# Eight-stage transformer kernel: first-batch feed-forward products inside the attention's last frame, block reciprocals on VectorE, a dealt-out weight rounding, three-operand scale steps

**Profiler page.** One profiled execution on the slowest core, in us unless ns is written; L12 is line 12 of the kernel. 1 busy time (PEld: TensorE's weight loads), 2 busy tenths in 40 slices (PEclk: granted clock), 3 DMA queues, 4 the chain that ended last, 5 costly groups with the idle time before them and its releaser, 6 DMA issues.

```text
span 2063.6 us, 33125 instructions
## 1 busy us (share of the span) xinstructions
PE 1811.4 (88%) x11885; PEld 815.9 (40%) x11885; DVE 1298.7 (63%) x3442; ACT 1043.0 (51%) x1768; POOL 709.3 (34%) x796
## 2 busy tenths in 40 slices
PE   4898888667669999988999999999999958999998
PEld 1233333234434444444445443333223234444443
DVE  3777777469867877761101114999899546666663
ACT  1566666522216666653322321888888834444432
POOL 4376676545522233201111102222223036444420
PEclk9899999777859999998999997999999978999999
DMA  6354222000033224400000020333222010000000
GB/s 132 98 140 95 63 63 63 1 17 1 0 101 85 63 63 103 84 2 3 0 0 1 0 57 6 98 81 70 63 63 63 2 51 1 6 6 6 6 11 11
DMA packets 67963, 91.68 MB, mean 44 GB/s; under 512 B 10924, under 2 KB 61340, under 8 KB 62924
## 3 DMA queue, kind: packets, MB, share of 16 engines
q1 hardware_dynamic: 66072, 89.04, 18.0%
q10 hardware_dynamic: 1728, 0.53, 0.2%
HBM read 49.30 MB, written 39.85 MB: 43 GB/s over the span
## 4 chain that ended last, share of the span: by engine, by line
PE 55%; issue 6%; DVE 4%; ACT 4%; DMA 2%; SPq 1%; POOL 1%; DVEq 0%; ACTq 0%; POOLq 0%
PE ps L1435 5%; PE ps L412 5%; PE ps L1447 5%; PE ps L2878 4%; PE ps L386 3%; PE ps L1412 3%; PE ps L370 3%; PE ps L2148 3%; PE ps L398 3%; PE ps L2150 2%; PE ps L2166 2%; PE ps L354 2%; PE ps L332 2%; DMA Qst<-mT 2%; ACT Pr L593 2%
## 5 line engine op out<-in xcount | busy, mean ns | idle before, releaser
L702 DVE TENSOR_REDUCE mx<-ps 128x1 f32<-128x512 f32 (+3 forms) x1024 | 534.3, 583 | 111.1 <-PE ps L354 82.6
L600 ACT ACTIVATE Pr<-ps 128x1024 f32<-128x1024 f32 (+3 forms) x512 | 348.0, 707 | 184.7 <-PE ps L337 95.9
L593 ACT ACTIVATE Pr<-ps 128x512 f32<-128x512 f32 x512 | 275.4, 601 | 44.9 <-PE ps L386 38.1
L354 PE MATMUL ps<-Kst,Qst 63*128 63x512 bf16 (+3 forms) x1024 | 223.2, 317 | 57.3 <-DVE mx L702 29.2
L698 DVE CUSTOM_DVE_ANT_0 vs<-ps,cT 128x512 f32<-128x512 f32 (+3 forms) x512 | 225.9, 488 | 63.2 <-PE ps L354 59.9
L332 PE MATMUL ps<-Qst,Kst 64*128 64x512 bf16 (+3 forms) x1024 | 223.4, 312 | 20.0 <-ACT Pr L600 8.3
L2906 POOL TENSOR_TENSOR ve<-mv,eps 128x4 f32<-128x4 f32 x41 | 8.3, 201 | 591.6 <-DVE mv L2895 591.6
L370 PE MATMUL ps<-Pr,V 128*32 128x512 f32 (+3 forms) x2048 | 198.4, 460 | 6.4 <-ACT ctxU L606 2.9
L398 PE MATMUL ps<-Kst,Qst 63*128 63x512 bf16 x512 | 172.5, 403 | 5.5 <-DVE mx L702 3.3
L412 PE MATMUL ps<-Pr,V 128*32 128x256 f32 x2048 | 164.6, 394 | 8.6 <-ACT ctxU L606 7.7
L386 PE MATMUL ps<-Qst,Kst 64*128 64x512 bf16 x512 | 157.2, 387 | 10.1 <-DMA Qst<-mT 5.8
(11 more groups left out here) (340 smaller groups left out, 3277.9 us busy)
## 6 DMA issues: line engine op xcount, KB each, us to landing
Qst<-parts_scratch SPq DMA_DIRECT2D x48, 384.0 KB, 6.3
Kst<-parts_scratch SPq DMA_DIRECT2D x48, 384.0 KB, 8.4
parts_scratch<-qpart SPq DMA_DIRECT2D x24, 384.0 KB, 2.7
parts_scratch<-kpart SPq DMA_DIRECT2D x24, 384.0 KB, 3.3
parts_scratch<-qpart SPq DMA_DIRECT2D x24, 256.0 KB, 2.9
parts_scratch<-kpart SPq DMA_DIRECT2D x24, 256.0 KB, 3.3
parts_scratch<-qpart SPq DMA_DIRECT2D x24, 128.0 KB, 2.8
parts_scratch<-kpart SPq DMA_DIRECT2D x24, 128.0 KB, 3.3
```

Of the source, the lines that this page charges most:

```text
L354: mm = pe.matmul(ps[:, 4 + a, lo:lo + W], k.Qst[rows, n.par, pair, P * it:P * it + P], k.Kst[rows, n.par, pair, 0:W], start=True, stop=True)
L593: act.activation(k.Pr[:, g % 2, 2 * (j // 2) + 1 - j % 2, :], ps[:, self.bank_t(b, g, j), :], ACT.Exp).then_inc(self.s_exp.sem, 1)
L600: act.activation(k.Pr[:, g % 2, 2 * tile:2 * tile + 2, 0:W], ps[:, 2 * tile:2 * tile + 2, 0:W], ACT.Exp).then_inc(self.s_exp.sem, 1)
L702: dve.tensor_reduce(k.mx[:, half, at:at + 1], ps[:, bank, lo:lo + W], AX_X, ALU.max, negate=True).then_inc(self.s_max.sem, 1)
```

**Old kernel.**

| | before |
|---|---|
| device time, median of three | 2067.47 us |
| the profiled execution: time, span | 2065.46 us, 2063.6 us |
| mean granted TensorE clock | 0.935 |
| PE, DVE, ACT, POOL busy | 88%, 63%, 51%, 34% of the span |
| block attention ends (last add to X) | 419.79 us |
| ALiBi attention's transpose behind its last add to X | 945.58 us |
| first hidden product of the ternary stage | 958.37 us |
| power of -1 on GpSimd | 32 times, 2907 ns each |

**Computes.**

```python
x = x + _L0_attn_ref(_layernorm(x), ...)   # 16 heads of 8; scores outside the causal 32-blocks are 0, not masked out
x = x + _L0_ffn_ref(_layernorm(x), ...)
x = x + _L1_attn_ref(_layernorm(x), ...)   # causal, ALiBi bias
x = x + _L1_ffn_ref(_layernorm(x), ...)
...
def fp4_quant_dequant(x):                  # blocks of 16 along the last dimension
    scale = jnp.max(jnp.abs(xb), axis=-1, keepdims=True) / 6.0
    scale = jnp.maximum(scale, jnp.float32(1e-12))
    xn = xb / scale
    idx = jnp.searchsorted(_MID, jnp.abs(xn))
    q = _GRID[idx] * jnp.sign(xn) * scale
def _L0_ffn_ref(x, w_gate, w_up, w_down):  # 128 -> 352 -> 128, x, h and the weights quantized
    h = jax.nn.silu(fp4_linear(x, w_gate)) * fp4_linear(x, w_up)
    return fp4_linear(h, w_down)
def _L1_ffn_ref(x, ...):                   # 128 -> 512 -> 512 -> 512 -> 128, weights of -1, 0, 1
    h = jax.nn.silu(_tlin(x, w1_w, w1_s)) * _tlin(x, w2_w, w2_s)
    h = jax.nn.gelu(_tlin(h, h1_w, h1_s), approximate=False)
    h = jax.nn.gelu(_tlin(h, h2_w, h2_s), approximate=False)
    return _tlin(h, w3_w, w3_s)
```

**Patch.**

- The four gate and up products of batch 0, their Silu and their products are moved for the FP4 stage into slots 8 to 13 of the block attention's last frame, and for the ternary stage into slots 4 to 12 of the ALiBi attention's last frame, together with the normalization and transposes of batches 0 and 1.
- The block attention's power of -1 on GpSimd becomes an add and a reciprocal on VectorE, in slots 2, 6, 10 and 14; the terms that don't depend on the context are computed for eight heads at a time.
- The FP4 weights' rounding, four operations on 128x1152, is taken out of one slot of frame NB - 1 and dealt to slots 2, 4, 8 and 10 of frame NB - 2.
- Two scale steps of each quantizer become three-operand instructions.
- In the FP4 stage GpSimd scales the next x before the hidden values.

```diff
@@ -750,6 +750,18 @@
             dve.wait_ge(self.s_rec.sem, self.s_rec.at(b, q + 1))
             dve.tensor_tensor(out, num, k.rec[:, :, :].unsqueeze(3).broadcast_to([P, NT, 4, DH]), ALU.mult)\
                .then_inc(self.s_ctx.sem, 1)
+
+        def inverse(b, q):
+
+            half, w = divmod(q, 2)
+            den = k.cT[:, q % 2, :].rearrange("p (t a c) -> p t a c", t=NT, a=4)[:, :, :, DH]
+            dve.wait_ge(self.s_cT_sb.sem, self.s_cT_sb.at(b, q + 1))
+            dve.wait_ge(self.s_part.sem, self.s_part.at(b, 3 * half + 1))
+            dve.tensor_tensor(k.dn2[:, :, :], k.dn[:, half, :, 4 * w:4 * w + 4], den, ALU.add)\
+               .then_inc(self.s_inverse.sem, 1)
+            dve.wait_ge(self.s_inverse.sem, self.s_inverse.at(b, 2 * q + 1))
+            dve.wait_ge(self.s_ctx.sem, self.s_ctx.at(b, q))
+            dve.reciprocal(k.rec[:, :, :], k.dn2[:, :, :]).then_inc(self.s_inverse.sem, 1)
 
         def frame(f):
...
@@ -769,6 +781,10 @@
                     dve.wait_ge(self.s_split.sem, self.s_split.at(nxt, 4))
                     dve.wait_ge(self.s_k_out.sem, self.s_k_out.at(f))
                     split(nxt, k.kf[:, :], k.kpart, 4)
+                if self.kind == "block" and s in (2, 6, 10) and prev.valid():
+                    inverse(prev, 1 + s // 4)
+                if self.kind == "block" and s == 14 and f.valid():
+                    inverse(f, 0)
                 if s == 1 and prev.valid():
                     context(prev, 1)
...
@@ -821,33 +837,33 @@
             pool.wait_ge(self.s_split.sem, self.s_split.at(n, at + 3))
             step(part[:, 2, :], k.rest[:, :], part[:, 1, :], ALU.subtract)
 
+        def later_terms(b, half):
+
+            E = k.E[:, b.par, half, :].rearrange("p (h t) -> p t h", t=NT)
+            heads = slice(8 * half, 8 * half + 8)
+            vs = k.vs[:, b.par, :].rearrange("p (t h d) -> p t h d", t=NT, h=H)[:, :, heads, :]
+            pool.wait_ge(self.s_E.sem, self.s_E.at(b, 1 + half))
+            pool.wait_ge(self.s_vs.sem, self.s_vs.at(b))
+            pool.wait_ge(self.s_ctx.sem, self.s_ctx.at(b.plus(-1), 2 * half + 2))
+            pool.tensor_tensor(k.dn[:, half], E, k.nlater[:, :].unsqueeze(2).broadcast_to([P, NT, 8]), ALU.mult)\
+                .then_inc(self.s_part.sem, 1)
+            pool.tensor_tensor(k.nm[:, half], vs, E.unsqueeze(3).broadcast_to([P, NT, 8, DH]), ALU.mult)\
+                .then_inc(self.s_part.sem, 1)
+
         def context(b, q):
 
-            quad = k.cT[:, q % 2, :].rearrange("p (t a c) -> p t a c", t=NT, a=4)
+            num = k.cT[:, q % 2, :].rearrange("p (t a c) -> p t a c", t=NT, a=4)[:, :, :, 0:DH]
             out = k.ctx_rows[:, :].rearrange("p (t h d) -> p t h d", t=NT, h=H)[:, :, 4 * q:4 * q + 4, :]
-            num, den = quad[:, :, :, 0:DH], quad[:, :, :, DH]
-            w = 4 * (q % 2)
-            E = k.E[:, b.par, q // 2, :].rearrange("p (h t) -> p t h", t=NT)[:, :, w:w + 4]
-            vs = k.vs[:, b.par, :].rearrange("p (t h d) -> p t h d", t=NT, h=H)[:, :, 4 * q:4 * q + 4, :]
-            pool.wait_ge(self.s_E.sem, self.s_E.at(b, 1 + q // 2))
-            pool.wait_ge(self.s_vs.sem, self.s_vs.at(b))
-            pool.wait_ge(self.s_part.sem, self.s_part.at(b, 5 * q))
-            pool.tensor_tensor(k.dn[:, :, :], E, k.nlater[:, :].unsqueeze(2).broadcast_to([P, NT, 4]), ALU.mult)\
-                .then_inc(self.s_part.sem, 1)
-            pool.tensor_tensor(k.nm[:, :, :, :], vs, E.unsqueeze(3).broadcast_to([P, NT, 4, DH]), ALU.mult)\
-                .then_inc(self.s_part.sem, 1)
+            half, w = divmod(q, 2)
             pool.wait_ge(self.s_cT_sb.sem, self.s_cT_sb.at(b, q + 1))
-            pool.wait_ge(self.s_part.sem, self.s_part.at(b, 5 * q + 1))
-            pool.tensor_tensor(k.dn2[:, :, :], k.dn[:, :, :], den, ALU.add).then_inc(self.s_part.sem, 1)
-            pool.wait_ge(self.s_part.sem, self.s_part.at(b, 5 * q + 2))
-            pool.tensor_tensor(k.nm2[:, :, :, :], k.nm[:, :, :, :], num, ALU.add)\
+            pool.wait_ge(self.s_part.sem, self.s_part.at(b, 3 * half + 2))
+            pool.wait_ge(self.s_ctx.sem, self.s_ctx.at(b, q))
+            pool.tensor_tensor(k.nm2[:, :, :, :], k.nm[:, half, :, 4 * w:4 * w + 4, :], num, ALU.add)\
                 .then_inc(self.s_part.sem, 1)
             if q == 0:
                 pool.wait_ge(self.s_c2_ps.sem, self.s_c2_ps.at(b.plus(-1)))
-            pool.wait_ge(self.s_part.sem, self.s_part.at(b, 5 * q + 3))
-            pool.tensor_tensor(k.rec[:, :, :], k.dn2[:, :, :],
-                               k.mone[:, 0:1].unsqueeze(2).broadcast_to([P, NT, 4]), ALU.pow)                .then_inc(self.s_part.sem, 1)
-            pool.wait_ge(self.s_part.sem, self.s_part.at(b, 5 * q + 5))
+            pool.wait_ge(self.s_part.sem, self.s_part.at(b, (3, 6, 7, 8)[q]))
+            pool.wait_ge(self.s_inverse.sem, self.s_inverse.at(b, 2 * q + 2))
             pool.tensor_tensor(out, k.nm2[:, :, :, :], k.rec[:, :, :].unsqueeze(3).broadcast_to([P, NT, 4, DH]),
                                ALU.mult).then_inc(self.s_ctx.sem, 1)
...
@@ -1014,23 +1032,35 @@
             inc(dve.tensor_reduce(self.amax[:, :, :], self.src(n), AX_X, ALU.max, apply_absolute_value=True),
                 self.s_amax)
             dve.wait_ge(self.s_amax.sem, self.s_amax.at(n))
-            inc(dve.tensor_scalar(scale[:, :, :], self.amax[:, :, :], 1.0 / 6.0, 1e-12, ALU.mult, ALU.max),
-                self.s_scale)
+            floor = self.k.floor[:, 0:1].unsqueeze(2).broadcast_to([P, *self.shape[0:2]])
+            inc(dve.scalar_tensor_tensor(out=scale[:, :, :], in0=self.amax[:, :, :], scalar=1.0 / 6.0, in1=floor,
+                                         op0=ALU.mult, op1=ALU.max), self.s_scale)
             dve.wait_ge(self.s_scale.sem, self.s_scale.at(n, 1))
-            inc(dve.tensor_scalar(self.over[:, :, :], scale[:, :, :], 1.0 + 2.0 ** -22, None, ALU.mult),
-                self.s_scale)
+            inc(dve.scalar_tensor_tensor(out=self.over[:, :, :], in0=scale[:, :, :], scalar=1.0 + 2.0 ** -22,
+                                         in1=scale[:, :, :], op0=ALU.mult, op1=ALU.max), self.s_scale)
             dve.wait_ge(self.s_scale.sem, self.s_scale.at(n, 2))
             inc(dve.reciprocal(self.inv[:, :, :], self.over[:, :, :]), self.s_scale)
         elif step == 1:
+            for part in range(4):
+                self.round(dve, n, part)
+
+    def round(self, dve, n, part):
+
+        if part == 0:
             dve.wait_ge(self.s_v.sem, self.s_v.at(n))
-            inc(dve.tensor_scalar(self.power, self.bits, self.EXPONENT, None, ALU.bitwise_and), self.s_magic)
+            dve.tensor_scalar(self.power, self.bits, self.EXPONENT, None, ALU.bitwise_and)\
+               .then_inc(self.s_magic.sem, 1)
+        elif part == 1:
             dve.wait_ge(self.s_magic.sem, self.s_magic.at(n, 1))
-            inc(dve.tensor_scalar(self.magic, self.magic, 1.0, self.HALF, ALU.max, ALU.mult), self.s_magic)
+            dve.tensor_scalar(self.magic, self.magic, 1.0, self.HALF, ALU.max, ALU.mult)\
+               .then_inc(self.s_magic.sem, 1)
+        elif part == 2:
             dve.wait_ge(self.s_magic.sem, self.s_magic.at(n, 2))
-            inc(dve.tensor_tensor(self.raised, self.v, self.magic, ALU.add), self.s_raised)
+            dve.tensor_tensor(self.raised, self.v, self.magic, ALU.add).then_inc(self.s_raised.sem, 1)
+        else:
             dve.wait_ge(self.s_raised.sem, self.s_raised.at(n))
             dve.wait_ge(self.s_y.sem, self.s_y.at(n.plus(-1)))
-            inc(dve.tensor_tensor(self.rounded, self.raised, self.magic, ALU.subtract), self.s_rounded)
+            dve.tensor_tensor(self.rounded, self.raised, self.magic, ALU.subtract).then_inc(self.s_rounded.sem, 1)
 
     def gpsimd(self, pool, n, step, free=None):
...
@@ -1112,6 +1142,13 @@
             n = N(None, s // 10)
             pe.wait_ge(self.s_w.sem, self.s_w.at(zero, 2))
             self.turn(pe, n, k.ps[:, 5, :])
+        elif s in (8, 9, 11, 12):
+            t = (8, 9, 11, 12).index(s)
+            if t == 0:
+                pe.wait_ge(self.s_w.sem, self.s_w.at(zero))
+                pe.wait_ge(self.before.s_exp.sem, self.before.s_exp.at(f.plus(-1)))
+            self.gate_product(pe, zero, t)
+            self.up_product(pe, zero, t)
 
     def early_scalar(self, act, f, s):
...
@@ -1124,14 +1161,16 @@
                .then_inc(self.s_w.sem, 1)
         elif s in (4, 10):
             self.turned(act, N(None, s // 10), k.ps[:, 5, :])
+        elif s in (8, 9, 11, 12):
+            self.gate_value(act, zero, (8, 9, 11, 12).index(s))
 
     def early_vector(self, dve, f, s):
         k, zero, one = self.k, N(None, 0), N(None, 1)
-        if f.c == NB - 1 and s == 3:
+        if f.c == NB - 3 and s == 8:
             dve.wait_ge(k.s_weights, 16 * len(k.loads))
             self.q_w.vector(dve, zero, 0)
-        elif f.c == NB - 1 and s == 10:
```

(148 more changed lines are left out.)

65 lines of the change are left out of this document (16 added, 49 removed).

**After the run.** Run time went down by 1.1%.

| | before | after |
|---|---|---|
| device time, median | 2065.96 us | 2039.95 us |
| after / before, 95% interval | | 0.9885 (0.9866 to 0.9905) |
| the profiled execution: time, span | 2065.46, 2063.6 us | 2043.07, 2041.2 us |
| mean granted TensorE clock | 0.935 | 0.950 |
| POOL busy | 709.3 us | 608.3 us |

The kernel became 26 us faster by the medians (24 us by the ratio). The same events in both traces show where; the last column is the change of the stretch, not of the event.

What follows compares the result with a forecast made beforehand. The prediction saw the change act at two seams' latency chains and in the first stage, where TensorE and VectorE take turns. Terms 7 + 7 + 2 + 2 + 5 - 3 = 20 us gave 2047 us, 2036 to 2059 8 times in 10.

Steps and rivals of the forecast that it cites:

- The ternary seam: Between ALiBi attention's last add to X and the first hidden products, 12.8 us behind a transpose: 7 us gained by ready gated values.
- The FP4 seam: Between block attention's last add to X and the hidden values' reduction, 11.2 us: 7 us gained, plus 2 us for earlier weights.
- Weights ready earlier: At the FP4 seam, weights that are ready earlier gain 2 us.
- Rounding dealt out: Rounding in one piece makes TensorE wait 4.04 us for a row maximum; in four slots its work stays, gaining 2 us.
- Scale steps and GpSimd's order: FP4 stage: new form avoids 0.7 us once a frame beside GpSimd; with GpSimd's new order, 5 us gained.
- Cost on VectorE: Add and reciprocal four times a batch, where row maxima release TensorE, and possible waits for GpSimd's terms: 3 us lost.
- The rival that VectorE, stuck in order behind GpSimd's terms: At every inverse VectorE holds back row maxima by 1 us, 32 times: about 2076 us; chance of slower 0.04.

**Why the prediction was right in sign and range, and where its sum was off.**

The time fell by 26 us by the medians, to 2039.95, and by 24 us by the ratio to runs on the same chip; forecast were 20 us, 2047, with a range from 2036 to 2059. The outcome is mostly the two seams between a stage's last batch and the next stage's first products, which the change filled, and the slow powers in the first of them, which it took out. Undoing its parts one at a time cost 12.0 us (ternary products), 7.6 us (FP4 products), 10.1 us (reciprocals) and 3.1 us (rounding dealt out); undoing GpSimd's new order gained 9.7 us. Together that is 23 us, close to the measured 24, but each of the five numbers is uncertain by 5 to 7 us, and the 3.1 can't be told from zero.

That the sum of 20 us came near is in part luck: the two seams and the powers were worth about twice the 16 us counted for them, and a term of +5 us was a loss in truth.

- **The ternary seam: mechanism right, term of 7 us too small.** With the stage's first products put back behind the attention the kernel took 12.0 us more. In the trace the stretch from the attention's last add to the first hidden product fell from 13.5 to 1.5 us. The prediction counted 7 of a possible 11 or 12 us because the new products would delay the attention's own last steps. They hardly did: the attention's last frame took 33.4 us without them and 33.9 on average with them (31.4 to 35.6). TensorE had been idle for 7.3 of the 33.4 us before, at a granted clock of 0.86; with the products it was 0.90 in one trace and 1.00 in another, so the added work went partly into idle time and partly into the higher clock.
- **The FP4 seam: mechanism right, terms of 7 + 2 us far too small.** The hidden values' first reduction came 22.9 us earlier in the trace (3.5 + 12.1 + 9.0 us from three stretches, less 1.8). With batch 0's gate and up products alone put back behind the attention the kernel took 7.6 us more, about the 7 us counted for the seam. What was mis-sized is the power of -1: it was priced as one instruction of 2.9 us at the end of the chain, within those 7 us. With it back on GpSimd alone the kernel took 10.1 us more and the last frame 44.2 instead of 33.4 us. It stands there four times, and three of them are in the chain, ahead of other work that waits for GpSimd. An add of 0.2 and a reciprocal of 0.25 us on VectorE take their place.
- **Weights ready earlier, 2 us: not confirmed.** With the weights' scaling and rounding back in the next-to-last frame the last frame kept its 33.4 us, and TensorE's 1.9 us wait for the weights in the trace before didn't come back: with no power ahead of it, GpSimd starts the weights' last product 4.6 us behind the frame's start, where before it started 7.6 us behind it. What earlier weights would give with the powers still there was not run.
- **Rounding dealt out, 2 us: not contradicted, not shown.** With the scaling and rounding back in one piece the kernel took 3.1 us more, and TensorE waited 4.7 us for it once more. But the same three frames, with the rounding dealt out, vary from 129.3 to 132.9 us over ten traces, against 132.5 in one piece.
- **Scale steps and GpSimd's order, 5 us gained: wrong in sign.** The stage got longer, from 19.3 us a batch on average to 19.8. The prediction hoped that a scale step in the three-operand form would be free of the 0.7 us that one lost beside GpSimd, once a frame. That step failed: with GpSimd's old order the two two-operand steps took 1688 and 636 ns on average, since one of them waits for GpSimd's long product, and the three-operand step that waits took 2158 ns. With the two-operand form put back alone the time stayed (2041.0 us). The new order of GpSimd (x's product ahead of the hidden values' long one) then laid its 2.6 us product beside x's first rounding operation, which took 2.79 instead of 0.43 us; with the old order put back alone the kernel took 2031.8 us, 0.9838 of before against 0.9885 after.

  That the step waits because of where its source lies was tested directly: with the source in PSUM it took 0.18 us beside the same product. Which property of the SBUF read makes it wait was not separated. The Trainium skill's page "SBUF — State Buffer", section "Who interferes with whom", names two cases in which VectorE contends with GpSimd: a VectorE instruction in a mode that uses two ports, and one with two SBUF inputs beside a GpSimd instruction that reads SBUF. Whoever issues first gets the shared ports for the whole instruction, and the other is blocked until it ends. These traces agree: a three-operand step issued at 491.53 us, 0.65 us behind the start of GpSimd's product, ended at 493.51, where the product ended at 493.47. By the page's second case a second SBUF operand could not have freed the step.
- **Cost on VectorE, 3 us: about right.** Batches in the block attention's steady part take 42.05 us where they took 41.74, 0.3 us each, some 2 us over the stage; with add and power back on GpSimd they took 41.88, so about half of it is the work on VectorE. The rival that VectorE, stuck in order behind GpSimd's terms, would cost 32 us didn't come, as these 0.3 us a batch show; GpSimd is busy 51 us less over four batches there (124.0 to 73.0 us).

The lowest time has the kernel with the change but without the new order and form, and with x's maxima in PSUM: 2029.69 us, 0.9829 of before (0.9812 to 0.9846), where the kernel after took 0.9878 on the same chip. In the traces its FP4 stage is 4 us shorter than without the PSUM source; the device times of the two (0.9829 and 0.9837) don't differ clearly.

**What to carry to other kernels.**

Where TensorE sets the time, a seam between two stages can be worth its whole length, as the ternary one was here (12.0 us for a stretch that was 12.0 us longer). Count the latency chain behind the last batch, each slow instruction as often as it stands in it, and look at the granted clock around the gap. Fill the gap with the next stage's first products, in slots where TensorE stands idle between small steps. Before an instruction is moved or reshaped to get free of a neighbour, look at what its wait is for: here the wait moved from a 128x32 step to a 128x512 one and grew, and of what was tried only another memory for the source removed it. And read a stage's time per batch over all its batches: single ones differed by 1 us here.

**What the runs showed of the hardware.**

- A power of -1 on 128x16 elements takes GpSimd 2907 ns; a reciprocal of the same size on VectorE 253 ns.
- A three-operand VectorE step (128x32, both tensor inputs in SBUF) took 2158 ns on average beside a GpSimd product that reads SBUF, and 192 ns without one. The two-operand step with its one source in SBUF took 1688 ns on average in that place and 182 ns without the product; with the source in PSUM and the output in SBUF it took 178 ns beside the product.
- A VectorE reduction (128x512 to 128x32) that reads SBUF took 684 ns beside the same product, and 674 ns in the kernel after, where GpSimd is idle meanwhile.
- In the middle of the block attention TensorE has its full granted clock (1.00) before and after; in the attention's last frame it had 0.71 before and 0.90 after.
- At the start of the ternary stage a pair of matmuls of 128x512 took 1.91 us behind the gap and 1.02 us a few us later, at the full clock.
